# Attention blocks all in 64x64 matmul tiles, one key tile at a time, with three score banks in turn

**Profiler page.** The page is one execution under the profiler, slowest core; times in us unless marked ns, Lnnn a source line. Parts: engine busy times, 40 slices in busy tenths (PEclk is TensorE's granted clock), DMA queues, the critical chain, the costliest instruction groups (busy, mean ns, idle before and its releaser), DMA issues. The chain is left out here.

```text
span 2808.7 us, 46925 instructions
## 1 busy us (share of the span) xinstructions
PE 2711.5 (97%) x18660; PEld 1011.6 (36%) x18660; DVE 2173.8 (77%) x2564; ACT 1454.0 (52%) x1564; POOL 2027.6 (72%) x1196
## 2 busy tenths in 40 slices
PE   4999999999999999999999999999999999799898
PEld 2433333334333333344333333343333333344343
DVE  7788888848888888577888888488888884688785
ACT  4555555665555556655555556655555555254332
POOL 2788888897888888867888888978888888200022
PEclk9999999999999999999999999999999999999999
DMA  5100000001000000041000000010000000521022
GB/s 222 52 1 1 1 1 1 1 2 66 1 1 1 1 1 1 2 152 52 1 1 1 1 1 1 2 31 1 1 1 1 1 1 2 171 77 53 30 90 90
DMA packets 26833, 78.49 MB, mean 28 GB/s; under 512 B 1920, under 2 KB 2176, under 8 KB 25600
## 3 DMA queue, kind: packets, MB, share of 16 engines
q1 hardware_dynamic: 25648, 73.01, 7.5%
q10 hardware_dynamic: 976, 2.63, 0.3%
HBM read 58.86 MB, written 16.78 MB: 27 GB/s over the span
## 5 line engine op out<-in xcount | busy, mean ns | idle before, releaser
L579 POOL TENSOR_TENSOR acc_pool<-acc_pool,prob 128x512 f32<-128x512 f32 (+1 forms) x992 | 1765.0, 1779 | 286.3 <-ACT prob L644 166.0
L644 ACT ACTIVATE prob<-ps,exp_scale 128x1024 f32<-128x1024 f32 x1024 | 1092.1, 1110 | 939.8 <-PE ps L894 849.6
L1004 DVE TENSOR_REDUCE m_part<-ps 128x2 f32<-128x1024 f32 x1024 | 1244.1, 1221 | 371.1 <-PE ps L814 342.9
L875 PE MATMUL ps<-prob,vals 128*64 128x512 f32 x3584 | 867.8, 605 | 0.0
L814 PE MATMUL ps<-k_hi,q_hi 64*128 64x512 f16 x2048 | 389.2, 381 | 13.2 <-DVE m_part L1004 12.5
L1099 DVE TENSOR_TENSOR ps<-ps,prob 128x512 f32<-128x512 f32 x500 | 345.3, 691 | 61.7 <-ACT prob L644 61.7
L875 PEld LDWEIGHTS ps<-prob,vals 128*64 128x64 f32 x3584 | 217.3, 136 | 431.2 <-issue 306.8
L886 PE MATMUL ps<-q_hi,k_hi 64*128 64x512 f16 x1792 | 340.0, 376 | 1.8 <-ACT vals L628 1.8
L886 PE MATMUL ps<-q_hi,k_lo 64*128 64x512 f16 x1792 | 340.0, 376 | 0.0
L886 PE MATMUL ps<-q_lo,k_hi 64*128 64x512 f16 x1792 | 340.0, 376 | 0.0
L894 PE MATMUL ps<-m_rows,shift 64*128 64x512 f16 x1792 | 339.3, 376 | 0.0
(11 more groups left out here) (141 smaller groups left out, 1952.5 us busy)
## 6 DMA issues: line engine op xcount, KB each, us to landing
xt<-in_x SPq DMA_DIRECT2D x32, 512.0 KB, 4.4
xf<-in_x SPq DMA_DIRECT2D x4, 2048.0 KB, 16.7
xn<-in_x SPq DMA_DIRECT2D x16, 512.0 KB, 7.1
x_scratch<-y_tile SPq DMA_DIRECT2D x16, 512.0 KB, 5.3
rows<-x_scratch SPq DMA_DIRECT2D x8, 576.0 KB, 5.0
rows<-x_scratch SPq DMA_DIRECT2D x8, 544.0 KB, 4.6
xt<-x_scratch SPq DMA_DIRECT2D x4, 1024.0 KB, 5.0
y_tile<-x_scratch SPq DMA_DIRECT2D x4, 1024.0 KB, 5.1
```

The lines of the kernel that those rows point to most:

```text
L579: nc.gpsimd.tensor_tensor(acc[:, part], acc[:, part], tile[:, part], ALU.add).then_inc(pool_add, 1)
L644: nc.scalar.activation(prob[:, n % PBUF], g.ps_s[:, kt % 2].rearrange("p h n -> p (h n)"), ACT.Exp, scale=g.exp_scale[:]).then_inc(exp_don ...
L875: last = mm(g.ps_o[own[h], :], vals[:, kt, own[h]], prob[:, n % PBUF, h * TB:(h + 1) * TB], start=(kt == 0), stop=(kt == KT - 1))
L1004: v.tensor_reduce(m_part[:, block % 2, :, u], source, AX.X, ALU.max).then_inc(mx_used, 1)
```

**Timings so far.**

| what | before |
|---|---|
| time, median of 3 (lowest to highest) | 2810.61 us (2810.32 to 2810.92) |
| profiled execution, its time and span | 2810.87 us, 2808.7 us |
| TensorE matmuls busy | 2711.5 us, 97% |
| VectorE busy | 2173.8 us, 77% |
| GpSimd busy | 2027.6 us, 72% |
| ScalarE busy | 1454.0 us, 52% |
| copies of the output at 301.7 and 369.2 us, one per block | 67.5 us from block to block |
| VectorE adding one head of a tile (L1099) | 500 times, 691 ns each |
| GpSimd adding a tile, both heads or one (L579) | 992 times, 1,779 ns on average |
| ScalarE copying 512 columns (L676) | 597 ns each |

**Reference program.**

```python
def layer0(x):                       # x: (2, 256, 64, 64), 4 heads of 64 channels, 4096 tokens
    xn = group_norm(x, weight, bias)                       # 32 groups
    q, k, v = split(einsum('oc,bchw->bohw', qkv_weight, xn) + qkv_bias)
    attn = softmax(einsum('bhdk,bhdq->bhkq', q, k) / sqrt(64), axis=-1)
    out = einsum('bhkq,bhdq->bhdk', attn, v)
    return x + einsum('oc,bchw->bohw', proj_weight, out) + proj_bias

def layer1(x):                       # batch norm, relu, 3x3 convolution with 1-bit weights, twice
    h = conv3x3(relu(batch_norm(x, gamma0, beta0)), sign_weights(w0))
    h = conv3x3(relu(batch_norm(h, gamma1, beta1)), sign_weights(w1))
    return h + x
```

**Modification.** All blocks take the 64x64 form for scores, maxima and values, so that the values of the lower 64 and the upper 64 keys of a tile go into two banks that VectorE adds at the end of each block. TensorE goes by one key tile at a time (scores, one unit of maxima, the values of three tiles earlier), and column sums take the place of the values in tile 3. The scores of a tile take two of three banks in turn, and the exponential is taken per head (512 columns each), so that the next tile's scores wait only for the first head of this one. The reciprocals of the sums go in 8 parts, not 4. GpSimd adds its first two tiles without a copy; VectorE adds one head of 14 tiles, not 16 (30 of 32 in the last block, not 21). The row maxima are written by one operation, not two.

```diff
+LAG = 3
+SUMS_AT = LAG
+OUTPUT_AT = LAG - 1
+NEGATE_AT = KT - 1 - LEAD
+HALF_AT = KT - 3
+ROWS_AT = KT - 2
+def values_after(first, kt):
+    if first:
+        return [0] if kt == LAG - 1 else [kt - LAG] if kt > LAG else []
+    if kt == LAG:
+        return []
+    return [kt - LAG] if kt < LAG else [kt - LAG - 1] if kt < KT - 1 else [kt - LAG - 1, kt - LAG]
-DVE_HALVES = list(range(11, 27))
-LAST_HALVES = list(range(11, KT))
+DVE_HALVES = [12, 13, 14, 16, 17, 18, 20, 21, 22, 24, 25, 26, 27, 28]
+LAST_HALVES = list(range(2, KT))
+NP = 8
+DIVIDE_AT = {LAG + 1 + part: part for part in range(NP)}
+def score_bank(it, kt, h):
+    return (2 * (it % NB * KT + kt) + h) % 3
...
-                    nc.scalar.activation(prob[:, n % PBUF], g.ps_s[:, kt % 2].rearrange("p h n -> p (h n)"),
-                                         ACT.Exp, scale=g.exp_scale[:]).then_inc(exp_done, 1)
+                    for h in range(2):
+                        nc.scalar.activation(prob[:, n % PBUF, h * TB:(h + 1) * TB], g.ps[:, score_bank(it, kt, h)],
+                                             ACT.Exp, scale=g.exp_scale[:]).then_inc(exp_done, 1)
...
             def maxima_of(it0, units):
                 for unit in units:
+                    block, u = unit
+                    t, kb = u // NB, u % NB
                     pe.wait_ge(mx_used, 1 + it0 * UNITS + PLACE[unit])
-                    maximum(it0, unit, g.ps_max)
+                    for h in range(2):
+                        for side in own:
+                            first = block * TB + t * P + side.start
+                            last = mm(g.ps_max[side, h], q_hi[own[h], first:first + HD],
+                                      k_hi[own[h], kb * TB:(kb + 1) * TB], start=True, stop=True)
+                    last.then_inc(mx_ready, 1)
...
-            def square_values(n):
-                pe.wait_ge(exp_done, n + 1)
+            def values(n):
+                pe.wait_ge(exp_done, 2 * (n + 1))
                 kt = n % KT
                 for keys, into in ((own[0], g.ps_o), (own[1], o_upper)):
                     for h in range(2):
                         last = mm(into[own[h], :], vals[keys, kt, own[h]], prob[keys, n % PBUF, h * TB:(h + 1) * TB],
                                   start=(kt == 0), stop=(kt == KT - 1))
                 last.then_inc(g.pv_done, 1)
+            def scores(it, qb, kt):
+                if kt or qb:
+                    pe.wait_ge(exp_done, 2 * (it * KT + kt) - 1)
                 for k, q in ((k_hi, q_hi), (k_lo, q_hi), (k_hi, q_lo)):
                     for h in range(2):
+                        for side in own:
+                            first = kt * P + side.start
+                            mm(g.ps[side, score_bank(it, kt, h)], k[own[h], first:first + HD], q[own[h], cols(qb)],
                                start=(k is k_hi and q is q_hi), stop=False)
...
+                for kt in range(KT):
+                    scores(it, qb, kt)
+                    maxima_of(it0, units_of(qb, kt))
+                    if kt == ROWS_AT and not last:
                         pe.wait_ge(half_copied, it + 1)
                         max_rows(it + 1, g.ps_misc)
+                    if kt == SUMS_AT and sums_left(it):
+                        column_sums(it - 1)
+                    for old in values_after(first, kt):
+                        if old == 0 and first:
                             pe.wait_ge(mx_used, 1 + it0 * UNITS + len(STAGE_UNITS))
+                        elif old == 0:
                             pe.wait_ge(o_copied, it + 1)
+                            pe.wait_ge(o_summed, it)
+                        values(it * KT + old)
...
+            def add_upper(it):
+                dve.wait_ge(o_copied, it + 2)
+                v.tensor_tensor(o_raw[:], o_raw[:], o_upper, ALU.add).then_inc(o_summed, 1)
...
+                for kt in range(KT):
+                    if kt == LAG and not first:
+                        add_upper(it - 1)
+                    maxima_of(it0, units_of(qb, kt))
+                    if kt == NEGATE_AT and not last:
+                        negate_max(it + 1)
+                    if kt == ROWS_AT and not last:
                         write_max_rows(it + 1, (qb + 1) % 2, g.ps_misc)
+                    if kt in DIVIDE_AT and sums_left(it):
+                        divide(it - 1, DIVIDE_AT[kt])
+                    if kt:
+                        add_half(it, kt - 1)
```

More of the change, by code:

```diff
@@ L67, with units_of @@
 PER_BATCH = 2 * (NB - XS) + NB
-GROUPS_A = KT // 2
 LEAD = 3
[L72 to L79, removed]
+LAG = 3
[4 more added lines that the diff above has]
+ROWS_AT = KT - 2
+def units_of(qb, kt):
+    at = (qb + 1) * UNITS + kt + LEAD
+    return [(at // UNITS, at % UNITS)] if at < NB * UNITS else []
+def values_after(first, kt):
[4 more added lines that the diff above has]
+    return [kt - LAG] if kt < LAG else [kt - LAG - 1] if kt < KT - 1 else [kt - LAG - 1, kt - LAG]
 def first_units(kb):
@@ L114, in unit_places @@
     for qb in range(NB):
-        for group in range(GROUPS_A):
-            order += units_of(qb, group)
+        for kt in range(KT):
+            order += units_of(qb, kt)
     return {unit: i for i, unit in enumerate(order)}
@@ L122 @@
 assert len(PLACE) == PAIR_UNITS
-DVE_HALVES = list(range(11, 27))
-LAST_HALVES = list(range(11, KT))
-HALF_AT = 29
-DIVIDE_AT = {(4, 0): 0, (4, 1): 1, (5, 0): 2, (5, 1): 3}
-NP = len(DIVIDE_AT)
+DVE_HALVES = [12, 13, 14, 16, 17, 18, 20, 21, 22, 24, 25, 26, 27, 28]
+LAST_HALVES = list(range(2, KT))
+NP = 8
+DIVIDE_AT = {LAG + 1 + part: part for part in range(NP)}
 PS = TB // NP
-SUMS_AT = 2
-SPLIT_AT = 8
+SPLIT_AT = 16
+def score_bank(it, kt, h):
+    return (2 * (it % NB * KT + kt) + h) % 3
 def halves(it):
@@ L430, in attention @@
     ident = g.const[:, IDENT:IDENT + P]
-    mask = g.const[0:QT, MASK:MASK + TB].rearrange("p (a n) -> p a n", a=QT)
+    mask = g.const[:, MASK:MASK + TB].rearrange("p (a n) -> p a n", a=QT)
     with ExitStack() as ctx:
@@ L452, in attention, with acc_dve @@
         max_pair = [g.ps_max, g.ps[:, 6:8, :]]
-        acc_dve = g.ps_misc
-        o_upper = g.ps[:, 4, :]
+        o_upper = g.ps[:, 3, :]
+        def acc_dve(it):
+            return g.ps[:, 4, :] if it % NB == NB - 1 else g.ps_misc
         xn_ready = [sem(f"xn_ready{c}") for c in range(CB)]
@@ L558, in split_x @@
             def split_x(it0, n):
-                pool.wait_ge(x_hi_ready, it0 + n + 1)
+                pool.wait_ge(x_hi_ready, (it0 + n + 1) * CB)
                 pool.wait_ge(x_lo_ready, (it0 + n) * CB)
@@ L569, in sums @@
                     n = it * KT + kt
-                    pool.wait_ge(exp_done, n + 1)
+                    pool.wait_ge(exp_done, 2 * (n + 1))
                     tile = prob[:, n % PBUF]
                     if kt == 0:
+                        continue
+                    if kt == 1:
                         if it >= 2:
                             pool.wait_ge(sum_ready, it - 1)
-                        nc.gpsimd.tensor_copy(acc, tile).then_inc(pool_add, 1)
+                        nc.gpsimd.tensor_tensor(acc, prob[:, (n - 1) % PBUF], tile, ALU.add).then_inc(pool_add, 2)
                         continue
@@ L643, in softmax @@
                             act.wait_ge(dve_add, halves_until(old // KT, old % KT))
-                    nc.scalar.activation(prob[:, n % PBUF], g.ps_s[:, kt % 2].rearrange("p h n -> p (h n)"),
-                                         ACT.Exp, scale=g.exp_scale[:]).then_inc(exp_done, 1)
-                    if kt == 1 and not first:
+                    for h in range(2):
+                        nc.scalar.activation(prob[:, n % PBUF, h * TB:(h + 1) * TB], g.ps[:, score_bank(it, kt, h)],
+                                             ACT.Exp, scale=g.exp_scale[:]).then_inc(exp_done, 1)
+                    if kt == OUTPUT_AT and not first:
                         copy_output(it - 1)
@@ L658, in softmax @@
                             normalize(input_after, i // CB, i % CB)
-                        elif 0 <= i < XS * CB + HS:
-                            split_x(input_after, i - XS * CB)
+                        elif 0 <= i < (XS + HS) * CB:
+                            split_part(input_after, i // CB - XS, i % CB)
                 if last:
@@ L669, in copy_half @@
                     act.wait_ge(tot_ready, it)
-                nc.scalar.activation(half_sum[:], acc_dve, ACT.Copy).then_inc(half_copied, 1)
+                nc.scalar.activation(half_sum[:], acc_dve(it), ACT.Copy).then_inc(half_copied, 1)
             def copy_output(it):
@@ L709, in split_x, with split_part @@
                     act.wait_ge(q_done, it0 + n - HS + 1)
-                nc.scalar.activation(x_hi[:, n % HS], xn[:, n % XS], ACT.Copy).then_inc(x_hi_ready, 1)
+                nc.scalar.activation(x_hi[:, n % HS], xn[:, n % XS], ACT.Copy).then_inc(x_hi_ready, CB)
+            def split_part(pair, n, c):
```

(100 more changed lines are left out.)

**After the run.** New time over old: 0.978, so faster.

The kernel after the change takes 2748.88 us (median of 4, 2748.66 to 2749.55) against 2810.61 us: 0.978 of the time before, 95% interval 0.976 to 0.980, 61.7 us less. The granted clock of TensorE was 0.993 of full speed (0.994 before).

The account below looks back on a forecast made before the run. TensorE, busy 97% of the span, was taken to bound the attention. 2811 - 116 (tile shape) + 22 (VectorE stalls) + 14 (last blocks) = 2731 us; predicted 2,730, 8 times in 10 between 2,698 and 2,775.

Parts of the forecast that it names:

- forecast of a faster kernel: Whole kernel: 2,730 us against 2811; chance of faster 0.88, of no change 0.03, of slower 0.09.
- changes of tile shape: TensorE, usual blocks: two changes per two-tile group cost 0.26 us; 16 groups in 28 blocks, 116 us less.
- way to a slower kernel: Every tile: short exponentials and single bank round chain at 2.26 us against 2.11, ending near 2,945 us; slower overall 0.09.
- loss in the last blocks: Last blocks: scores wait for the first head's exponential, about 1.85 us a tile against 1.72; 14 us in all.
- VectorE's stalls: Usual blocks: reduction and add nearly fill 1.935 us; reciprocals, upper-bank add, negated maxima fall between; 0.8 us a block, 22 us.

**Why the time fell by 62 us, and why not by 116.**

**The forecast of a faster kernel was right, and so was its cause: changes of tile shape.** The forecast read from the kernel before that two tiles took 4.13 us in mixed shapes and would take 3.87 in 64x64 tiles throughout, 0.26 us per pair of tiles, 116 us in 28 usual blocks. After the change a tile takes 1.937 us on the mean, 3.87 per pair: 115 us off. That it is the shape, and not the finer steps, was shown in two ways. With everything else of the change kept and only the values in 128x64 tiles, each tile took 2.21 us and the kernel 3034 us, of which 41 us belong to a slower operation that stood in for the add of the upper bank; with only the maxima in 64x128 tiles, 2.20 us and 2968 us. Both are slower than the kernel before, which changed shape once there and back per two tiles and not per tile. Where the shape changes, the next matmuls start about 0.1 us later than the usual 0.216 us step into a group of float16 matmuls or out of one, and about 0.15 us late behind the float32 values (1.01 us until the scores against 0.86). A change in the column split alone is enough: 0.32 us instead of 0.22 on either side of the 64x128 maxima. The Trainium skill has a reason, on its page "TensorEngine Tiling (Array Packing)", under Tiling Modes: changing the tiling mode, and not just the tile, drains the engine. The later starts agree with that; a drain itself no run shows.

**The new round through ScalarE fits, barely.** The forecast's way to a slower kernel was that scores, exponentials and scores again would be chained on every tile, at 2.26 us. That chain exists. A tile's scores wait for the first head's exponential of the tile before, and their weights arrive 0.11 us before they are needed. When they had to wait for the second head too, every tile took 2.43 us and the kernel 3218 us. Waiting for one head only, which an exponential per head allows, is therefore a condition of the gain, though not its source.

**The loss in the last blocks was sized right per tile.** The forecast took 1.85 us per tile there against 1.72, because no maxima lie between the scores and the next scores. It measured 1.85. The forecast's 3.5 us a block and 14 in all do not follow from that: 32 tiles at 0.13 us are 4.2 us a block, 17 in all. With a fourth bank in those blocks the tile went back to 1.72 us and the kernel to 2733.5 us, 15.4 us less.

**The mis-sized term is VectorE's stalls: 22 us forecast, about 34 measured, and at one spot.** From the blocks' starts, the 28 usual blocks fell by 76 us in all, so that 115 - 76 = 39 us came back there (76 less some 15 in the last blocks is about the 62 measured). The forecast spread its 0.8 us per block over tight tiles, where a reduction of 1.22 us and an add of 0.69 had to fit into 1.94. They do fit: 28 of 32 tiles take TensorE's own 1.94 us. Most of the loss is the last tile but one of a block, 3.49 us. There TensorE must write the next block's row maxima into the bank of VectorE's half sum, and waits until VectorE has negated the maxima, reduced another unit and added tile 28, and ScalarE has copied the sum. The forecast had named the negated maxima, but at their work, not at the way they are held up. On VectorE that operation of 128x8 elements took 0.17 us where no GpSimd add ran beside it, and otherwise ended 0.03 us after a GpSimd add, 0.43 to 0.89 us long after the change. Written by ScalarE instead, it let the kernel go from 2748.9 to 2734.3 us; with VectorE's last add also moved from tile 28 to tile 23, to 2718.2 us. The usual blocks are then 34 us shorter, at 63.44 us each, and the rest of the kernel some 3 us longer. So 34 of the 39 us were this queue at the end of the block. Moving the add alone made it worse, 2771.8 us: GpSimd then added both heads of tile 28 when the negation came, and held it 2.0 us. Giving VectorE's share of tile 28 to GpSimd gained nothing (2749.4 us): the usual blocks fell by 11 us, but the last blocks took 11 us longer, waiting for GpSimd's sums.

The other 5 of the 39 us were not tried by themselves. The traces put about as much at the column sums, which have a shape of their own: the two tiles that they bear on, the fourth and the last of a block, take 1.12 us above two plain ones, 0.26 us a block more than the 0.86 us that the column sums took before, next to values of their own shape. The finer reciprocals, GpSimd's start without a copy and the single write of the row maxima were not tried by themselves either.

**What to carry to other kernels.**

Read the step between matmuls of different tile shapes off the timeline, and count the changes: giving one shape to all that runs in a loop can be worth more than the largest shape for each part, as the 115 us here. When a loop is tightened until its bottleneck engine has no gap, look for the one iteration that is longer than the rest, and follow its wait back through every engine's queue; a median tile hides it. A tiny operation with a long and varying duration may be a wait in disguise: compare its end with what the other engines end at that moment before moving work around it.

**What the runs showed of the hardware.**

- A VectorE operation from SBUF to SBUF (float32 to float16, 128x8) did not run beside a GpSimd add: in the kernels before and after and in the run with the moved add, all 28 that met one ended 0.03 us after it, 0.43 to 2.33 us long, against 0.17 us without. VectorE's reductions from PSUM (1.22 us) and adds of an SBUF and a PSUM input (0.69 us) ran beside the same adds at full pace. The operation with both inputs in SBUF that stood in for the add of the upper bank took 2.83 us beside a GpSimd add and 0.69 where none held it. The holding goes both ways: in the last blocks after the change, 18 subtractions with both inputs in SBUF began 0.01 to 0.02 us before a GpSimd add and took their usual 0.68 us, and these adds took 1.80 us in place of 1.27. The page "SBUF — State Buffer" of the Trainium skill, under "Who interferes with whom", says that the two engines share one pair of SBUF ports, that whichever issues first holds it for its whole length, and which VectorE instructions need it: tensor_scalar in a mode with two ports, and those with two SBUF inputs while GpSimd reads SBUF. These durations agree; the ports themselves no run shows.
- Shape changes cost about 0.27 us for one there and back per tile, with the values as with the maxima.
